# Zeroing key and value pads by DMA, and scaling batch 0 ahead of the mask products, in a cross-attention and mixture-of-experts kernel

### What does this kernel compute?

```python
# x: (4, 512, 128), ctx: (4, 154, 128), all float32
Q, K, V = heads(layernorm(x) @ Wq + bq), heads(ctx @ Wk + bk), heads(ctx @ Wv + bv)
mask = mean(abs(ctx), axis=-1) > 0.8                    # one flag for each key
w = nan_to_num(softmax(where(mask, Q @ K.T / sqrt(8), -inf)))
x = x + merge(w @ V) @ Wo + bo
h = layernorm(x)
probs = softmax(h @ router_w + router_b); weights = top2(probs)
x = x + gelu(h @ sw1 + sb1) @ sw2 + sb2 + sum_e weights[e] * (gelu(h @ rw1[e] + rb1[e]) @ rw2[e] + rb2[e])
```

### Which lines change?

Four things change.

- GpSimd no longer zeroes `kdr`, `kd` (batches 2 and 3), `va` and `vb`. It makes one tile of 256 float32 zeros early, and the sync engine starts four DMAs that repeat it into these tiles. GpSimd waits for the two value DMAs and then sets the ones of the value tiles as before. The same zeros, read as float16, serve the DMAs that clear the sorted rows in DRAM.
- The mask products are a step of their own, `maskmat`, made for two batches at a time by one instruction over both key parts: batches 0 and 1 behind the scaling of batch 0 and the bias columns, batches 2 and 3 much later.
- TensorE turns the scaled batch 0 (`norm1`) ahead of the mask rows; VectorE takes the bias columns ahead of the mask products.
- The planned times are written out per step and engine instead of being put together from a start and lags. Within a step of maxima the units stand 0.35 apart in all batches, where batches 1 to 3 had 0.45 or 0.46. The four sums of a group are one step.

```diff
+TIMES = {                     # planned time of each step, by engine
...
+    "masks":    {"at": ((0, 0),), "DVE": (-32.39,)},
+    "maskmat":  {"at": ((0, 0), (1, 0)), "DVE": (-29.4, 2.9)},
+    "maskrows": {"at": ((0, 0), (1, 0)), "PE": (-21.5, 3.2), "DVE": (-21.5, 3.2)},
+    "columns":  {"at": ((0, 0),), "PE": (-29.77,), "DVE": (-31.8,)},
+    "scale1":   {"at": ((0, 0),), "DVE": (-31.82,)},
+    "norm1":    {"at": ((0, 0), ...), "PE": (-23.52, ...), "ACT": (-23.52, ...)},
...
+GAPS = {"maxima": 0.35, "scores": 1.0}
...
-        ("columns", 0, 0): -29.77, ("masks", 0, 0): -32.6,
-        ("maskrows", 0, 0): -25.97, ("maskrows", 1, 0): 3.2,
-    MAXIMA_GAP = (0.35, 0.45, 0.46, 0.45)
...
-        zeros16 = sb("zeros16", [128, 2 * D], f16)
+        zeros = sb("zeros", [128, 2 * D])
...
@@ sync engine, behind the loads of x
+            sp.wait_ge(zeros_made, 1)
+            def zero(to, done):
+                flat = to.rearrange("p (n z) -> p n z", z=2 * D)
+                sp.dma_start(flat, zeros[:, :].unsqueeze(1).broadcast_to([128, flat.shape[1], 2 * D])).then_inc(done, 16)
+            zero(va[:, :, :, :].rearrange("p b h r -> p (b h r)"), values_zeroed)
+            zero(vb[:, :, :, :, :].rearrange("p b s g r -> p (b s g r)"), values_zeroed)
+            zero(kd[:, 2:4, :, :, :].rearrange("p b s g k -> p (b s g k)").bitcast(f32), keys_zeroed)
+            zero(kdr[:, 2:4, :, :, :].rearrange("p b s g k -> p (b s g k)").bitcast(f32), keys_zeroed)
@@ GpSimd
+            pool.memset(zeros[:, :], 0.0).then_inc(zeros_made, 1)
             pool.memset(wkS[:, :, :, :], 0.0)
...
-                    pool.wait_ge(masks_ready, 1)
-                    pool.memset(kdr[:, 2:4, :, :, :].bitcast(f32), 0.0)
-                    pool.memset(kd[:, 2:4, :, :, :].bitcast(f32), 0.0).then_inc(keys_zeroed, 1)
-                    pool.memset(va[:, :, :, :], 0.0)
-                    after(pool.memset(vb[:, :, :, :, :], 0.0))
+                    pool.wait_ge(values_zeroed, 32)
                     after(pool.memset(va[:, :, :, DH:DH + 1], 1.0))
@@ VectorE
-                    after(nc.vector.tensor_scalar(maskcol[:, :, :], asum[:, :, :], THRESHOLD, -BIG, ALU.is_le, ALU.mult))
+                    nc.vector.tensor_scalar(maskcol[:, :, :], asum[:, :, :], THRESHOLD, -BIG, ALU.is_le, ALU.mult).then_inc(maskcol_ready, 1)
+                elif name == "maskmat":
                     dve.wait_ge(consts_made, 1)
-                    for bb in range(B):
-                        nc.vector.tensor_scalar(maskmat[:, 0, bb, :], masksel[:, :], maskcol[:, 0, bb:bb + 1], None, ALU.mult)
-                        last = nc.vector.tensor_scalar(maskmat[0:KR, 1, bb, :], masksel[0:KR, :], maskcol[0:KR, 1, bb:bb + 1],
-                                                       None, ALU.mult)
-                    last.then_inc(masks_ready, 1)
+                    dve.wait_ge(maskcol_ready, 1)
+                    two = slice(2 * b, 2 * b + 2)
+                    nc.vector.tensor_tensor(maskmat[:, :, two, :], masksel[:, :].unsqueeze(1).unsqueeze(1).broadcast_to([128, 2, 2, 128]),
+                                            maskcol[:, :, two].unsqueeze(3).broadcast_to([128, 2, 2, 128]), ALU.mult).then_inc(masks_ready, 1)
...
-                        dve.wait_ge(keys_zeroed, 1)
+                        dve.wait_ge(keys_zeroed, 32)
@@ TensorE
-                    pe.wait_ge(masks_ready, 1)
+                    pe.wait_ge(masks_ready, b + 1)
```

More of the change, by code:

```diff
@@ L13 @@
 from contextlib import ExitStack
+TIMES = {
+    "turn_ctxA": {
+        "at": ((0, 0),),
+        "PE": (-36.68,),
+        "ACT": (-35.0,),
+    },
+    "turn_ctxB": {
+        "at": ((0, 0),),
+        "PE": (-30.55,),
+        "ACT": (-26.22,),
+    },
+    "columns": {
+        "at": ((0, 0),),
+        "PE": (-29.77,),
+        "DVE": (-31.8,),
+    },
+    "masks": {
+        "at": ((0, 0),),
+        "DVE": (-32.39,),
+    },
+    "maskmat": {
+        "at": ((0, 0), (1, 0)),
+        "DVE": (-29.4, 2.9),
+    },
+    "maskrows": {
+        "at": ((0, 0), (1, 0)),
+        "PE": (-21.5, 3.2),
+        "DVE": (-21.5, 3.2),
+    },
+    "spread": {
+        "at": ((0, 0),),
+        "PE": (-1.45,),
+        "DVE": (-0.65,),
+    },
+    "valuesA": {
+        "at": ((0, 0),),
+        "PE": (-0.68,),
+        "DVE": (-0.6,),
+    },
+    "valuesB": {
+        "at": ((0, 0),),
+        "PE": (-0.28,),
+        "DVE": (0.18,),
+    },
+    "turn_b1": {
+        "at": ((0, 0),),
+        "PE": (20.64,),
+        "DVE": (20.59,),
+    },
+    "split_router": {
+        "at": ((0, 0),),
+        "DVE": (5.76,),
+    },
+    "split_w": {
+        "at": ((0, 0), (1, 0)),
+        "ACT": (32.07, 37.02),
+    },
+    "pad_weights": {
+        "at": ((0, 0),),
+        "ACT": (-24.98,),
+    },
+    "pad_bias": {
+        "at": ((0, 0),),
+        "DVE": (-33.14,),
+    },
+    "scale1": {
+        "at": ((0, 0),),
+        "DVE": (-31.82,),
+    },
+    "scale2": {
+        "at": ((3, 0),),
+        "DVE": (86.54,),
+    },
+    "ctx4": {
+        "at": ((0, 0),),
+        "ACT": (-3.18,),
+    },
+    "experts": {
+        "at": ((0, 0), (1, 0)),
+        "PE": (64, 81),
+    },
+    "place": {
+        "at": ((0, 0), (1, 0)),
+        "PE": (54.6, 72.3),
+        "DVE": (55.0, 72.7),
+    },
+    "scatter": {
+        "at": ((0, 0), (1, 0)),
+        "POOL": (57.8, 76),
+    },
+    "sorted": {
+        "at": ((0, 0), (1, 0)),
+        "SP": (70, 78),
+    },
+    "collect": {
+        "at": ((0, 0), (1, 0), (2, 0)),
+        "POOL": (96, 97, 102),
+    },
+    "combine": {
+        "at": ((0, 0), (1, 0), (2, 0)),
+        "DVE": (103.5, 106.2, 111),
+    },
+    "up": {
+        "at": ((0, 0), (0, 1), (0, 2), (0, 3), (0, 4), (0, 5), (0, 6), (0, 7), (0, 8), (0, 9), (0, 10), (0, 11), (0, 12), (0, 13), (0, 14), (0, 15), (0, 16), (0, 17), (0, 18), (0, 19), (0, 20), (0, 21)),
+        "PE": (81.3, 82.6, 83.9, 85.2, 86.5, 87.8, 89.1, 90.4, 91.7, 93.0, 94.3, 95.6, 96.9, 98.2, 99.5, 100.8, 102.1, 103.4, 104.7, 106.0, 107.3, 108.6),
+        "ACT": (81.3, 82.6, 83.9, 85.2, 86.5, 87.8, 89.1, 90.4, 91.7, 93.0, 94.3, 95.6, 96.9, 98.2, 99.5, 100.8, 102.1, 103.4, 104.7, 106.0, 107.3, 108.6),
+        "DVE": (82.44, 83.74, 85.04, 86.34, 87.64, 88.94, 90.24, 91.54, 92.84, 94.14, 95.44, 96.74, 98.04, 99.34, 100.64, 101.94, 103.24, 104.54, 105.84, 107.14, 108.44, 109.74),
+    },
+    "down": {
+        "at": ((0, 0), (0, 1), (0, 2), (0, 3), (0, 4), (0, 5), (0, 6), (0, 7), (0, 8), (0, 9), (0, 10), (0, 11), (0, 12), (0, 13), (0, 14), (0, 15), (0, 16), (0, 17), (0, 18), (0, 19), (0, 20), (0, 21)),
+        "PE": (84.5, 85.8, 87.1, 88.4, 89.7, 91.0, 92.3, 93.6, 94.9, 96.2, 97.5, 98.8, 100.1, 101.4, 102.7, 104.0, 105.3, 106.6, 107.9, 109.2, 110.5, 111.8),
+        "DVE": (84.95, 86.25, 87.55, 88.85, 90.15, 91.45, 92.75, 94.05, 95.35, 96.65, 97.95, 99.25, 100.55, 101.85, 103.15, 104.45, 105.75, 107.05, 108.35, 109.65, 110.95, 112.25),
+    },
+    "send": {
+        "at": ((0, 3), (0, 4), (0, 5), (0, 6), (0, 7), (0, 8), (0, 9), (0, 10), (0, 11), (0, 12)),
+        "SP": (88.4, 89.7, 91.0, 92.3, 93.6, 94.9, 96.2, 97.5, 98.8, 100.1),
+    },
+    "low_w": {
+        "at": ((0, 0), (1, 0), (0, 1), (1, 1), (0, 2), (1, 2), (0, 3), (1, 3), (0, 4), (1, 4), (0, 5), (1, 5), (0, 6), (1, 6), (0, 7), (1, 7), (0, 8), (1, 8)),
+        "POOL": (44.09, 44.13, 44.17, 44.21, 44.25, 44.29, 44.33, 44.37, 44.41, 44.45, 44.49, 44.53, 44.57, 44.61, 44.65, 44.69, 44.73, 44.77),
+    },
+    "keys": {
+        "at": ((0, 0), (0, 1), (0, 2), (0, 3), (1, 0), (1, 1), (1, 2), (1, 3)),
+        "PE": (-8.63, -3.96, -0.17, 1.87, 8.46, 13.44, 15.5, 20.12),
+        "ACT": (-8.72, -4.05, -0.26, 1.78, 8.37, 13.35, 15.41, 20.03),
+        "DVE": (-7.88, -3.21, 0.58, 2.62, 9.21, 14.19, 16.25, 20.87),
+    },
+    "stats1": {
+        "at": ((0, 0), (1, 0), (2, 0), (3, 0)),
+        "DVE": (-33, -4.08, 17.56, 36.01),
+        "POOL": (-26.23, 2.69, 24.33, 42.78),
+    },
+    "norm1": {
+        "at": ((0, 0), (1, 0), (2, 0), (3, 0)),
+        "PE": (-23.52, 4.61, 21.96, 44.81),
+        "ACT": (-23.52, 4.61, 21.96, 44.81),
+    },
+    "residual": {
+        "at": ((0, 0), (1, 0), (2, 0), (3, 0)),
+        "POOL": (1.88, 14.59, 18.39, 19.56),
+    },
+    "turn_o": {
+        "at": ((0, 0), (1, 0), (2, 0), (3, 0)),
+        "PE": (22.45, 42.6, 64.79, 83.93),
+        "ACT": (22.23, 42.38, 64.57, 83.71),
+    },
+    "project": {
+        "at": ((0, 0), (1, 0), (2, 0), (3, 0)),
+        "PE": (24.96, 43.19, 64.95, 84.57),
+        "DVE": (24.78, 43.01, 64.77, 84.39),
+    },
+    "stats2": {
+        "at": ((0, 0), (1, 0), (2, 0), (3, 0)),
+        "DVE": (26.12, 46.79, 64.88, 85.7),
+        "POOL": (28.45, 49.12, 67.21, 88.03),
+    },
+    "turn_f": {
+        "at": ((0, 0), (1, 0), (2, 0), (3, 0)),
+        "PE": (28.05, 48.9, 67.53, 88.94),
+        "ACT": (28.05, 48.9, 67.53, 88.94),
+        "DVE": (28.26, 49.11, 67.74, 89.15),
+    },
+    "route": {
```

(115 more changed lines are left out.)

### What did one profiled run look like?

How to read it: one execution, slowest core, us unless ns; L and a number is a source line. 1 busy time by engine, 2 the same in 40 slices (tenths; PEclk the granted TensorE clock), 3 DMA queues, 4 the chain that set the end, 5 groups by cost and what they waited for, 6 DMA issues and landing times.

```text
span 277.5 us, 5272 instructions
## 1 busy us (share of the span) xinstructions
PE 211.6 (76%) x1572; PEld 126.0 (45%) x1572; DVE 206.1 (74%) x610; ACT 146.6 (53%) x289; POOL 113.0 (41%) x154
## 2 busy tenths in 40 slices
PE   2457958986788777888748848689996999999860
PEld 1323724432244333443315333233985877776550
DVE  7959598889997689775886714662796676879974
ACT  2222035455456698656442424657965855698630
POOL 5780770000032503976037746164020002777870
PEclk9999599999999999999997977999997999999996
DMA  6100006692000000000001110921801221443312
GB/s 191 35 0 1 13 1 187 187 286 65 2 1 1 3 1 1 2 2 1 0 12 58 48 38 11 180 76 44 149 4 40 76 77 49 126 125 80 84 34 83
DMA packets 30523, 16.47 MB, mean 59 GB/s; under 512 B 12316, under 2 KB 29217, under 8 KB 30497
## 3 DMA queue, kind: packets, MB, share of 16 engines
q1 hardware_dynamic: 28657, 12.86, 18.5%
q0 software_dynamic: 1536, 3.15, 4.0%
q10 hardware_dynamic: 304, 0.13, 0.2%
HBM read 5.58 MB, written 7.86 MB: 48 GB/s over the span
## 4 chain that ended last, share of the span: by engine, by line
DVE 33%; PE 32%; issue 13%; POOL 12%; ACT 6%; DMA 2%; POOLq 0%; DVEq 0%; SPq 0%; ACTq 0%
POOL kd L487 10%; DVE mx L820 6%; PE banks L960 4%; PE banks L1129 3%; PE banks L1099 3%; PE banks L1091 3%; PE banks L1113 3%; PE banks L1072 2%; PE banks L1142 2%; DVE kdr L783 2%; DVE qs L814 2%; DVE xb L708 2%; PE banks L1035 2%; PE banks L1125 2%; DVE krest L774 2%
## 5 line engine op out<-in xcount | busy, mean ns | idle before, releaser
L820 DVE TENSOR_REDUCE mx<-banks 128x2 f32<-128x308 f32 x128 | 55.0, 473 | 11.1 <-PE banks L1099 10.4
L632 ACT ACTIVATE pr<-banks 128x512 f32<-128x512 f32 x80 | 45.9, 591 | 16.4 <-PE banks L1113 16.2
L1099 PE MATMUL banks<-kd,qs 128*128 128x308 f16 x128 | 35.1, 305 | 14.6 <-DVE mx L820 11.7
L443 POOL TENSOR_TENSOR rstd<-varp,powc 128x4 f32<-128x4 f32 x8 | 8.7, 1086 | 77.9 <-DVE varp L680 77.9
L487 POOL DMA_INDIRECT kd<-yg,slot x24 | 28.9, 1206 | 25.9 <-DMA yg<-pr 18.9
L1034 PE MATMUL banks<-w2h,hh 128*128 128x128 f16 (+1 forms) x176 | 34.0, 222 | 3.8 <-DVE hl L691 3.8
L1036 PE MATMUL banks<-w2h,hl 128*128 128x128 f16 (+1 forms) x176 | 34.1, 223 | 0.0
L1035 PE MATMUL banks<-w2l,hh 128*128 128x128 f16 (+1 forms) x176 | 34.0, 222 | 0.0
L477 POOL DMA_INDIRECT xg<-setup,slot x24 | 23.4, 974 | 20.0 <-DVE slot L901 13.3
L1099 PEld LDWEIGHTS banks<-kd,qs 128*128 128x128 f16 x128 | 12.7, 100 | 40.1 <-issue 30.8
L691 DVE TENSOR_TENSOR hl<-w,hh 128x1024 f16<-128x1024 f32 x22 | 26.8, 1220 | 3.3 <-ACT hh L577 3.0
(11 more groups left out here) (224 smaller groups left out, 487.4 us busy)
## 6 DMA issues: line engine op xcount, KB each, us to landing
yg<-pr SPq DMA_DIRECT2D x10, 256.0 KB, 2.3
xg<-zeros SPq DMA_DIRECT2D x1, 1536.0 KB, 7.1
xs<-in_x SPq DMA_DIRECT2D x4, 256.0 KB, 3.7
w<-in_L_ffn_rw SPq DMA_DIRECT2D x1, 1024.0 KB, 5.6
xg<-zeros SPq DMA_DIRECT2D x1, 1024.0 KB, 10.3
out_x<-xb SPq DMA_DIRECT2D x4, 256.0 KB, 2.2
xg<-setup,slot POOLq DMA_INDIRECT x24, 2.2
kd<-yg,slot POOLq DMA_INDIRECT x24, 3.2
```

Of the source, the lines that this page charges most:

```text
L632: act.activation(pr[:, k % PR, :], banks[:, SCOREB + k % 2, :], ACT.Exp, scale=SCALE).then_inc(exp_done, 1)
L820: nc.vector.tensor_reduce(mx[:, s, 2 * c:2 * c + 2, t], banks[:, n % MAXBANKS, 0:2 * KEYS].rearrange("p (g k) -> p g k", k=KEYS), axis=AX. ...
L1099: mm(banks[:, n % MAXBANKS, 0:2 * KEYS], qs[:, b % 2, s, t * 128:(t + 1) * 128], kd[:, b, s, 2 * c:2 * c + 2, 0:KEYS], start=True, stop=Tr ...
```

### What were the times without the change?

| what | value |
|---|---|
| median of 3 runs | 282.21 us (279.95 to 289.63) |
| profiled execution: time | 279.25 us |
| profiled execution: span | 277.5 us |
| granted TensorE clock, mean share of full | 0.955 |
| busy: TensorE, VectorE, ScalarE, GpSimd | 211.6, 206.1, 146.6, 113.0 us |
| VectorE's memsets at the start, keys of batches 0 and 1 | 1.45 to 4.17 us |
| rows of x for batch 0 landed | 4.89 us |
| first product of the values on TensorE (line 1080) | 28.27 us |

### What was expected?

It took GpSimd's memsets to limit VectorE in the first 16 us, then TensorE's mask rows. First keys 2.3 us earlier, about 0.5 us given back: net about 2 us off, 279.0 us, range 274.5 to 283.0.

### What happened to the run time?

New time over old: 1.0354, so slower.

The changed kernel takes 290.91 us (median; 289.37 to 293.5), the kernel before in the same runs 281.08 us: a ratio of 1.0354, 95% interval 1.0292 to 1.0417. It is slower, where a gain of about 2 us was forecast. Some executions of one kernel take 1.5% or more longer than its fastest; the medians in this document are over all executions, while the ratios and their intervals leave those long ones out.

What follows compares the result with a forecast made beforehand.

Steps and rivals of the forecast that it cites:

- the closer maxima: Maxima of batches 1 to 3 stand a little closer in the order; this may move a microsecond either way.
- The second mask product: It returns into the closely packed stage of VectorE and TensorE and gives back about 0.5 us.
- The first 16 us: Kernel head: GpSimd's memsets limit VectorE; without them the first keys start near 13.0 instead of 15.32 us, 2.3 us earlier.
- equal in size: Kernel head: equal-sized mask products start 0.2 us apart, while the scaling of batch 0 takes 3.18 us.
- The zeroing by DMA: DMAs move some 3.6 MB; value pads should be zero near 15 us and keys near 24, before they are needed.
- way to a slower time: Narrow SBUF writes at a fourth of the rate; value pads zero near 40 us, about 289 us; slower by over 2%: 0.08.
- The shift should reach the end: After the first keys VectorE and TensorE stay closely packed, so the 2.3 us earlier start should last to the kernel's end.

### Why was the prediction wrong?

- **The main cause: the closer maxima.** TensorE makes products of queries and keys from which VectorE takes row maxima; in the planned times the change puts these units 0.35 apart in batches 1 to 3, where they were 0.45 or 0.46 apart. The forecast named this smaller distance and sized it at "a microsecond either way", without a reason. That is the step that failed. Put into the kernel before as the only edit, it made 290.0 us of 282.35, a ratio of 1.0321 (1.0235 to 1.0407); taken out of the changed kernel, it brought the ratio from 1.0354 to 1.0027 (0.9996 to 1.0058). The changed times look like a shift of at most 0.8 us within a step of eight maxima, but they are only keys of a sort: the result is another order on TensorE and VectorE, and the engines never leave it.
- **How it costs time.** The products for the maxima have three banks, and each needs VectorE to have read the one three before. With more of them drawn ahead of sums and scores, TensorE stands at a maximum while work behind it is ready: near 60 us it waited 2.08 and 0.88 us, and the sums (softmax weights times values) began 3.86 us behind the last score product, where it had been 0.44 us. The Trainium skill, PSUM — Partial Sum Buffer, section "Engine vs sequencer instructions", says that matmuls start and complete in program order and that VectorE's and ScalarE's queues are first in, first out; the trace agrees: the sums, which lacked nothing from 59.93 us on, began at 62.22 us, behind both waiting products. It is not one engine's fault. With the new order on TensorE alone the ratio was 1.0378 (1.028 to 1.0477), and in one execution TensorE waited 19.7 us for these banks instead of 7.5; with it on VectorE alone the ratio was 1.0509 (1.0438 to 1.058), and VectorE's waits for these products rose from 8.4 to 19.3 us between 48 and 182 us. A new order on VectorE alone thus cost more than the same new order on both engines (1.0321). Between the first and the last of ScalarE's takings of sums the changed kernel lost 8.8 us: TensorE stood idle 6.1 us longer and was busy 2.7 us longer for the same 577 matmuls, with stretches of lower clock between 108 and 124 us. The stretch near 60 us makes 3.5 us of the 8.8; how the rest divides over its places was not shown.
- **The second mask product was mis-sized.** The change makes the mask products of batches 2 and 3 near 42 us, behind the last keys of batches 0 and 1. The forecast priced this at the product's own length, some 0.5 us given back to a busy VectorE. It took 0.69 us, but it stands behind the key copies in VectorE's order, and TensorE, whose next step was the mask rows, waited 2.76 us for it. Making this product right behind the first one was worth 1.5% (ratio 1.0203 instead of 1.0354, and 0.9882 instead of 1.0027 with the old distances of the maxima). With the old distances, two traces that differ in this product alone show what it costs: TensorE's mask rows began at 43.17 us instead of 40.99, 2.18 us later, and from there to ScalarE's taking of the first sums it took 8.77 us instead of 6.46, with the granted TensorE clock at 0.50 of full from 44 to 48 us, where it was 1.00 with the early product.
- **The first 16 us were right.** The forecast said that VectorE's scaling of batch 0 was held up by GpSimd's memsets, and that the first keys would start 2.3 us earlier without them. Without the memsets beside it the scaling took 1.11 us instead of 3.18; the first keys began at 12.92 us (13.0 foreseen, 15.32 before); the mask product over two batches took 0.68 us (0.7 foreseen). The mask products that the forecast called equal in size, 0.2 us apart, are by turns 128 and 32 rows high; the point does not hang on it. The Trainium skill, SBUF — State Buffer, section "Who interferes with whom", says that VectorE's copies and scalar operations can, in their two-port modes, take a pair of ports that they share with GpSimd, and that one then blocks the other for the whole instruction; the 3.18 and 1.11 us agree with it.
- **The zeroing by DMA was right.** A megabyte of value pads landed in 7.4 us and the pads were zero at 15.68 us (near 15 foreseen). The forecast's way to a slower time, value pads zero only near 40 us and a kernel of about 289 us, did not come about; that the measured 290.91 us lies close to that figure is chance.
- **"The shift should reach the end" was wrong as it stood.** The lead was to pass through the packed middle of the kernel, but that middle got another order. With the old distances and the early second product the kernel took 280.12 us against 282.35, ratio 0.9882 (0.977 to 0.9993): a gain of about 1%, with an interval that ends just below 1. In its trace ScalarE took the first sums 2.05 us earlier than before and the last of the 16 sums 1.58 us later (190.11 us against 188.53), with the granted TensorE clock at 0.57 from 100 to 104 us and at 0.73 and 0.85 from 136 to 144 us, where the kernel before had full clock. So even with nothing else worse it is not shown that the lead reaches the end at its face value.

The parts add up: 0.9882 for the kernel without the closer maxima and the late product, 0.0145 more for the late second product (1.0027 less 0.9882) and 0.0321 for the closer maxima give 1.0348; measured was 1.0354. The intervals of the parts are about 0.01 to either side, so that the sum comes this close is luck.

### What carries over to other kernels?

Where each engine works through a fixed list, a planned time is a sort key and not a cost: a change of such numbers has to be read as a change of order, engine by engine, and the question is what now stands ahead of ready work and whose answer it waits for. A small step that another engine waits for is priced by its place, not by its length: put where its engine was idle anyway (here 10 to 13 us), it cost nothing: the first keys still began at 12.92 us. When a change gains at the head and the total still loses, milestones that occur many times in both traces show where the lead is lost; the granted clock of the same stretch belongs beside them, as a lead of 2 us here was gone at the end of a stretch in which TensorE was busy 4.3 us longer for the same matmuls.

### What did the runs show of the hardware?

- A wait of TensorE was followed by a stretch at half clock in one kernel and not in its twin. With the old distances of the maxima and the late second product, TensorE's rows from 37.23 to 40.19 us are the same as with the early product, at full clock. Then it stood 2.68 us, and the first mask rows took 0.76 us instead of the 0.49 us of the twin, which had stood 0.51 us. The granted clock from 44 to 48 us was 0.50, the lower of the clock's two levels (1.2 of 2.4 GHz), against 1.00. So the late product cost 4.49 us up to the first taking of sums, 2.18 us by the wait and 2.31 us behind it; the 1.45% between the measured ratios of the two kernels is about 4.1 us. There is one trace of each. A wait of this length is not enough by itself: in the kernel before, TensorE stood 2.67 us before 39.27 us, and the clock was 1.00 from 36 to 44 us.
- In the changed kernel the slow stretch began ahead of the wait near 42 us: from 36 to 40 us the granted clock was 0.57, where the kernel before had 1.00. Windows of the changed kernel, of the one with the old distances and the late product, and of the one with the old distances and the early product (PE, PEld, DVE, ACT and POOL busy, then the granted clock, DMA share, GB/s):

```profile
35.00:50.00 15.00, 11.52 (x33) 6.01 (x33) 9.77 (x27) 3.78 (x8) 2.42 (x6) 0.66 0.54 158
```

```profile
35.00:50.00 15.00, 9.66 (x32) 5.34 (x32) 10.41 (x32) 3.96 (x8) 2.70 (x6) 0.77 0.53 156
```

```profile
35.00:50.00 15.00, 11.15 (x53) 5.49 (x53) 12.95 (x41) 6.48 (x12) 2.70 (x6) 1.00 0.52 157
```

TensorE was about as long busy in the changed kernel as in the last and got through 33 matmuls instead of 53.
- Zeroing by a repeated small tile was not free on the queue that starts it: the four issues took 0.74, 1.81, 2.21 and 3.68 us on the sync engine, each longer than the one before although their sizes were 1024, 1024, 1280 and 256 KB. Here the sync engine had nothing else to do until 27 us.
